# Fetching the second turn's rows ahead of the second expert's weights in two expert mixtures

## The edit

SyncE waits for the rows to be sent, and fetches the second turn's, before it issues the loads of expert 1's weights; before, it issued those loads first. The function serves both mixtures, so both change. Nothing else does; further turns of the first mixture run in its loop alone, in both kernels.

```diff
                 weights.load_up(sp, 0)
                 weights.load_down(sp, 0)
                 weights.load_bias(sp)
+                sp.wait_ge(rows_sent, SENT)
+                sp.dma_start(xr[:, :], sent[P:2 * P, :]).then_inc(x_in, 16)
                 weights.load_up(sp, 1)
                 weights.load_down(sp, 1)
-                sp.wait_ge(rows_sent, SENT)
-                sp.dma_start(xr[:, :], sent[P:2 * P, :]).then_inc(x_in, 16)
                 for e in range(E - PAIR):
                     sp.wait_ge(w1_free, e + 1)
                     weights.load_up(sp, e + PAIR)
```

## The computation

```python
# L0: E = 8 experts, hidden 512 (gate and up), the best 2 of each token
gu = jnp.einsum('th,ehf->tef', flat, gate_up_proj) + gate_up_bias
act = (clip(up) + 1) * min(gate, 7) * sigmoid(1.702 * min(gate, 7))
down = jnp.einsum('tei,eih->teh', act, down_proj) + down_bias
out = jnp.einsum('teh,te->th', down, w)          # w: softmax shares of the best 2

# L1: 8 experts, hidden 2048, the best 2, and a shared linear part
out = 0.5 * gelu(flat @ shared_W + shared_b)
for e in range(8):
    h = gelu(flat @ W1[e] + b1[e])
    out = out + combine[:, e:e + 1] * (h @ W2[e] + b2[e])
out = layernorm(out) * gamma + beta
```

## Where the time went without the edit

| | before |
|---|---|
| time, median of 3 runs | 1850.14 us (1845.87 to 1855.38) |
| profiled execution, its own time | 1860.83 us |
| its span | 1859.0 us |
| TensorE busy | 1700.3 us, 91% of the span |
| VectorE, ScalarE, GpSimd busy | 53%, 31%, 18% |
| mean granted TensorE clock | 0.941 of full speed |
| SyncE's queue, share of the 16 DMA engines' span | 35.0% |
| bytes moved | 246.79 MB |

### Profiler output for the unedited kernel

How to read it: one execution, slowest core, us unless ns; L and a number is a source line. 1 busy time by engine, 2 the same in 40 slices (tenths; PEclk the granted TensorE clock), 3 DMA queues, 4 the chain that set the end, 5 groups by cost and what they waited for, 6 DMA issues and landing times. The chain is left out here.

```text
span 1859.0 us, 23102 instructions
## 1 busy us (share of the span) xinstructions
PE 1700.3 (91%) x8822; PEld 1310.5 (70%) x8822; DVE 980.1 (53%) x1498; ACT 582.2 (31%) x1056; POOL 341.0 (18%) x294
## 2 busy tenths in 40 slices
PE   7899999999998989958999988989799897999994
PEld 4899999999985777733555656568587574666662
DVE  1669677686665434446999995463525320000004
ACT  4354444533522111112454422044335420111110
POOL 0430433133300010022455441100100010000002
PEclk9899999999998899977999988989898988999997
DMA  4331233122204547545346150520200093696832
GB/s 128 106 107 54 63 97 107 54 84 77 93 29 176 195 166 259 198 152 195 111 164 221 58 205 0 191 98 1 93 0 1 17 372 128 228 335 218 320 127 82
DMA packets 111204, 246.79 MB, mean 133 GB/s; under 512 B 14024, under 2 KB 43737, under 8 KB 106473
## 3 DMA queue, kind: packets, MB, share of 16 engines
q1 hardware_dynamic: 101952, 225.17, 35.0%
q10 hardware_dynamic: 6568, 11.54, 1.8%
q0 software_dynamic: 2560, 8.39, 1.4%
HBM read 225.68 MB, written 19.40 MB: 132 GB/s over the span
## 5 line engine op out<-in xcount | busy, mean ns | idle before, releaser
L374 PE MATMUL x_s_ps<-x_cxt,x_qs 128*128 128x400 f32 (+1 forms) x1152 | 245.8, 359 | 9.5 <-POOL x_qs L347 5.4
L1095 PEld LDWEIGHTS e_ps<-e_xg,e_w 128*128 128x128 f32 x1792 | 207.0, 192 | 34.5 <-issue 34.0
L400 PE MATMUL x_o_ps<-x_cx,x_pt 128*128 128x386 f32 (+1 forms) x1248 | 230.3, 343 | 0.0
L400 PEld LDWEIGHTS x_o_ps<-x_cx,x_pt 128*128 128x128 f32 (+1 forms) x1248 | 220.6, 190 | 1.4
L1095 PE MATMUL e_ps<-e_xg,e_w 128*128 128x128 f32 x1792 | 209.7, 276 | 8.3 <-issue 7.5
L374 PEld LDWEIGHTS x_s_ps<-x_cxt,x_qs 128*128 128x128 f32 x1152 | 206.9, 192 | 10.7 <-issue 10.6
L1087 PE MATMUL e_ps<-e_w,xt 128*128 128x512 f32 x352 | 162.1, 602 | 0.8 <-ACT xt L1432 0.5
L2127 PE MATMUL x_s_ps<-x_cxt,x_qs 128*128 128x512 f32 (+1 forms) x384 | 143.3, 530 | 7.8 <-POOL x_qs L2323 5.8
L1315 DVE COPY e_y<-e_ps 128x512 f32<-128x512 f32 x20 | 13.7, 687 | 240.1 <-PE e_ps L1087 240.1
L2127 PEld LDWEIGHTS x_s_ps<-x_cxt,x_qs 128*128 128x128 f32 x384 | 68.7, 196 | 86.1 <-issue 80.2
L450 DVE TENSOR_TENSOR x_pt<-x_t_ps,x_pt 128x512 fp32r<-128x512 f32 (+1 forms) x128 | 74.7, 586 | 92.6 <-ACT x_pt L540 92.2
(11 more groups left out here) (385 smaller groups left out, 2683.6 us busy)
## 6 DMA issues: line engine op xcount, KB each, us to landing
e_w<-in_L_ffn_W SPq DMA_DIRECT2D x16, 4096.0 KB, 18.1
x_cxt<-in_ctxT SPq DMA_DIRECT2D x8, 2401.5 KB, 9.3
x_cx<-in_ctx SPq DMA_DIRECT2D x8, 2304.0 KB
e_w<-in_L_ffn_gate_up_proj SPq DMA_DIRECT2D x8, 2048.0 KB, 8.2
x_stage<-in_ctxT SPq DMA_DIRECT2D x16, 768.0 KB, 4.4
x_stage<-in_ctx SPq DMA_DIRECT2D x16, 768.0 KB, 6.2
e_w<-in_L_ffn_down_proj SPq DMA_DIRECT2D x8, 1024.0 KB, 9.3
ff_w<-in_L_xattn_W SPq DMA_DIRECT2D x2, 4096.0 KB, 17.1
```

Source lines behind the costliest of these rows:

```text
L374: last = nc.tensor.matmul(s_ps[:, n, 0:b - a], qs[:, u % 2, p, c, :], cxt[:, q, c, a:b], start=(m + c == 0), stop=(m + c == len(PARTS) + C ...
L400: last = nc.tensor.matmul(o_ps[:, 0:WIDE], pt[0:rows, p, t, :], cx[0:rows, q, t, :], start=(t + m == 0), stop=(t + m == KT - 1 + len(PARTS ...
L1095: last = nc.tensor.matmul(u_ps[:, g % 2, a * PER + n, :], w1[:, e % PAIR, m, a * hidden + c * P:a * hidden + (c + 1) * P], xg[:, m, :], st ...
```

## Expected

TensorE was taken to bound the L1 mixture, with one idle hole. The hole of 9.91 us and 2.0 us of cold stretch summed to about 11.9 us, with half a microsecond allowed back, for 1838.7 us, range 1832 to 1847 us.

## Measured

Run time went down by 0.51%.

| | before | after |
|---|---|---|
| time, median of 22 runs each | 1853.34 us (1842.87 to 1866.67) | 1844.38 us (1830.11 to 1855.34) |
| ratio after to before | | 0.9949, 95% interval 0.9926 to 0.9972 |
| profiled execution, its own time | 1860.83 us | 1835.27 us |
| its span | 1859.0 us | 1833.5 us |

The account below looks back on a forecast made before the run.

Parts of the forecast that it names:

- The hole of 9.91 us goes whole: L1 mixture, ahead of the transposes of the second turn's rows: TensorE's idle 9.91 us vanishes, the fetch done near 1528 us.
- 2.0 us more come back because the clock no longer falls: L1 mixture, behind the hole: transposes and products, 1.12 and 8.54 us, return to 0.60 and 7.03 us, 2.0 us gained.
- Expert 1's weights still come in time: L1 mixture: weights start near 1525 us instead of 1507 us, in by about 1550 us, before expert 1's turn about 1562 us.
- The third turn's rows meet the tail of the weights, half a microsecond: L1 mixture: ScalarE's fetch of the third turn's rows comes near 1550.6 us, at the weights' tail; half a microsecond allowed.
- The L0 mixture gains nothing: L0 mixture: the 3.91 us hole stays; expert 1's 3 MB, started at 669 us, in by 679 us, before use at 686 us.
- the late landing of the sent rows: L1 mixture, ahead of the hole: the last rows sent take 10.85 us to land while expert 1's weights fill the DMA engines.
- the slow fetch: L1 mixture, ahead of the hole: fetching the second turn's rows takes 16.52 us under expert 1's weights, about 2.6 us in quiet.

## Looking back

### Why the prediction held, and where its terms were off

**The main cause of the measured gain: in the L1 mixture, 256 KB of rows that TensorE needed next stood in SyncE's queue behind the next expert's weights (8.9 MB with their bias rows), which it needed 24 us later than the rows.** Putting the fetch ahead of them, and issuing the weights only then, took the fetch from 16.5 to 2.7 us and TensorE's wait from 9.91 us to none. With the new order in that mixture alone the kernel's time was 0.9937 of before (0.9895 to 0.9979), with it in the L0 mixture alone it was 1.0003 (0.9962 to 1.0044).

**The forecast was 1838.7 us, faster by over 0.5%: 11.9 us less than 1850.14 us, with half a microsecond taken back, so 11.4 us net.** Measured were 1844.38 us against 1853.34 us, a ratio of 0.9949 (0.9926 to 0.9972), about 9 us. That the gain came out on the forecast's side of 0.5% is luck: the interval reaches from 0.28 to 0.74%. In the profiles the stretch from TensorE's asking to expert 1's first product went from 35.48 to 23.90 us, 11.6 us less, which is the forecast's 11.4 us within 0.2 us. The absolute time was forecast from three runs of before with a median of 1850.14 us; 22 runs gave 1853.34 us. So of the 5.7 us by which 1844.38 lies above 1838.7 us, some 3 us are that start value, and the other 2.5 us are within the interval of the ratio.

**Term by term.**
- *The hole of 9.91 us goes whole.* It did. The rows were forecast to be in TensorE's reach 6.7 us after the last send was issued; it took 4.0 us until the sends had landed and 2.7 us for the fetch, 6.7 us. The sends were not yet on quiet DMA engines: expert 0's last weights landed only at 1510.5 us, 2.9 us after the last send was issued. It did not matter, as the rows were in at 1514.3 us and TensorE asked at 1524.6 us.
- *2.0 us more come back because the clock no longer falls.* They did: the transposes and the 16 products took 0.60 and 7.03 us instead of 1.12 and 8.54. With the order of before and TensorE kept busy through the wait they took 0.66 and 7.03 us as well, at a granted clock of 1.00, so it was the idle time that took the clock down to 0.50 (1.2 GHz). The Trainium skill has this as the clock gate, 1.2 GHz when idle and 2.4 GHz when busy (TensorE: Matmul & The Clock Gate, "Part 1: The HAM clock gate"), and these traces agree: 0.50 of full speed in the idle hole (1544 to 1550 us before), 1.00 with the filler in it.
- *Expert 1's weights still come in time.* They did: its first product started without a wait for them. They took some 28 us from their first issue, where about 25 us had been forecast, and were in 8.8 us ahead of their use. In the L0 mixture it was 14.92 us from the second turn's transposes to expert 1's first product, with the order changed there alone and before.
- *The third turn's rows meet the tail of the weights, half a microsecond.* The right place, and near in size: the fetch took 4.0 us instead of 2.6 us and TensorE waited 0.75 us; with the change in L1 alone it took 4.4 us and the wait was 1.21 us. Against the 0.43 us that TensorE had waited at this place before, the net cost in the kernel after was 0.3 us, where half a microsecond had been allowed.
- *The L0 mixture gains nothing.* It took 186.2 us before and after; the wait there was 4.22 us after and 3.91 us before.

**Which half of the change does it.** The prediction named both the late landing of the sent rows (10.85 us) and the slow fetch, without dividing the gain between them. With the weights held back but the fetch behind them, the sends landed in 2.71 us, the fetch took 24.9 us, TensorE's wait grew to 14.83 us and the kernel was 0.4% slower (1.0002 to 1.0082). With the weights as early as before and the fetch moved to GpSimd's queue, the sends landed as late as ever, 10.91 us, the fetch took 8.6 us, the wait was 2.23 us, and 9.6 of the 11.6 us were gained. Holding back the weights alone thus gained nothing and made the stretch 5.1 us longer; getting the fetch out from behind them is worth most of the gain, and the last 2 us go with the quiet DMA engines (or in part with GpSimd's queue, whose own cost no run shows). The timed ratio with that queue, 0.9957 (0.9913 to 1.0002), just reaches 1, so the division rests on the traces.

**What stays open.** The two profiles differ by another 11.4 us that had built up before the L1 mixture began, and by 2.8 us between its start and TensorE's asking for the rows, where TensorE does the same work in both. Runs of one kernel spread over 24 us (1842.87 to 1866.67), so this belongs to the spread. The spread goes with the mean granted clock of a run: of the 22 runs of the kernel after, the fastest had 1830.11 us at 0.953 and the slowest 1855.34 us at 0.941, and over all 22 the correlation of time and clock is -0.93. Why the clock differs from run to run, in one and the same kernel, stays open.

### What to carry to other kernels

Look in each DMA queue for a small transfer that the critical engine needs next and that stands behind a large one that is needed later; the trace shows it as a landing time far above that of the same transfer elsewhere (here 16.5 us against 2.6 us). Before the large one is moved back, count its own slack: here it began 16.6 us later (41.1 instead of 24.5 us after the mixture's start), took some 28 us, and its user came about 9 us after it was in. A second queue for the small transfer, with the large one left as early as it was, gave most of the gain here (9.6 of 11.6 us in the trace) and is the thing to try where the large one has no slack. An idle wait of TensorE should be priced with the slow clock behind it, 2 us on 9.9 here.

### What the runs showed of the hardware

- The same 256 KB took 2.7 us to fetch on quiet DMA engines, 8.6 us from GpSimd's queue while 294 GB/s moved in all, 16.5 us in the weights' own queue with roughly half of them gone (274 GB/s in these 16.5 us, 4.5 MB with the fetch itself), and 24.9 us right behind all 8.9 MB. Behind the weights, the issue of this one small transfer held SyncE's queue for 7.06 us and 15.43 us, against 0.34 us ahead of them.
- Eight indirect writes of GpSimd's: the last landed 2.71 us after its issue on quiet engines, 4.0 us after it with expert 0's weights just coming in, and 10.85 to 10.91 us after it under the weights of expert 1.
- An idle wait of 2.23 us left TensorE at full speed (16 products in 7.03 us); waits of 9.91, 10.01 and 14.83 us did not (8.54, 9.42 and 8.71 us). A wait of 3.91 us in the L0 mixture did not either: the granted clock was 0.63 from 671 to 675 us, and the 4 products behind the transposes took 3.26 us, against 1.88 us a turn later. The slow clock cost 1.7 us there (7.47 us from the transposes to the next group of products, against 5.73 us a turn later) and 2.0 us behind the wait of 9.91 us, so its price hardly grew with the length of the wait.
